# Sending normed rows to expert order during attention, and expert results back to token order

## Chip, cores and metric

One core of one Trainium2 chip runs the whole program. The metric is device time in microseconds of one execution. Three executions of the kernel before gave 2322.02, 2323.19 and 2325.17 us; their median is 2323.19 us.

## What is computed

A transformer layer with modulation (adaLN), over 4 sequences of 1024 tokens of width 256: causal attention with 16 query heads over 4 key/value heads of 128, then a mixture of 32 experts, of which each token uses the 4 with the largest router probabilities.

```python
h = _layernorm(x) * (1 + ca) + sa
x = x + ga * attention(h, Wq, Wk, Wv, Wo, head_scale)        # 4 x 1024 tokens, causal, rotary
h = _layernorm(x) * (1 + cb) + sb
probs = softmax(h @ router_w.T); rw, sel = top_k(probs, 4); rw = rw / sum(rw)
out = sum over the 4 chosen experts e of rw_e * (silu(h @ gate_w[e].T) * (h @ up_w[e].T)) @ down_w[e].T
x = x + gb * out
```

Everything is float32; the attention's products run as three passes over a high and a low part.

## The kernel before

**Three blocks.** `prepare` (the first 62 us) loads constants and weights, splits the weights into high and low parts and computes the modulation. `attention` is one block of five instruction streams. `experts` is the mixture: a loop over 160 tiles of 128 rows, then the combination of the four results of each token.

**A planner sets the order.** `jobs()` lists the work of each engine as (what, key, time it takes, what it needs, landing), in units of 10 ns, and `plan()` gives each engine a fixed order. It always takes the job with the smallest (time at which it can start, key). A job that needs nothing can start at once on an idle engine, whatever its key. `("copy up", 0)`, a 3 MB copy of expert weights from DRAM to DRAM, is such a job of SP. Each engine then runs its stream strictly in that order.

**The second norm and the router** belong to the last query-group of each batch, 8 tiles of 128 tokens. For each tile: `add_out` on POOL (L1049, L1051) completes the attention's row in `ysum`, `row_stats2` and `row_rstd2` give the moments, `norm2` on ACT (L775) writes the normed row into `hrow`, a ring of 2, `turn_h` and `fill_logits` on PE and `find_top`, `set_hot`, `set_slots` on DVE give for each token four experts and its rank among the rows of each. `shift2` on POOL (L1085, L1087) modulates `hrow` in place; `store_h` on SP (L501) writes it to DRAM as `h2`, in token order. `norm2` waits for the store of two tiles before. `scatter` on POOL (L1093) writes the token's number, 4 bytes, into the table `idtab` in DRAM at the slot given by expert and rank: four indirect DMAs for each tile, 128 in all. SP also loads `xagain` (L486) and exchanges halves of the projected rows for the rotary embedding (`swap`, L507 and L508), and ACT loads the expert weights (L801, L802) and the down weights (L808) near the end.

**The end of attention.** The totals of each expert give the table of experts `etab` and of offsets `offtab`. POOL leaves the block when all scatters have landed; a barrier follows.

**The loop over 160 tiles.** `stepped` unrolls 16 steps. SP loads the 128 token numbers of a tile (`ids`, L1423). POOL gathers the rows by them from `h2` (`xg`, L1441, a ring of 8). PE turns them (L1473), multiplies by gate and up (L1482), turns the product (L1490) and multiplies by down (L1497). DVE copies the result into `y` (L1565), a ring of 8, and ACT stores two tiles at a time (L1524) into `ydram`, in expert order. Ahead of its part of the loop DVE computes, in `place_batch`, where in `ydram` each token's four results will lie (L1539 to L1550).

**The combination.** For each of 32 tiles of tokens POOL issues four indirect gathers from `ydram` (`yg`, L1451). ACT scales the first (L1532), DVE adds the other three (L1576), multiplies by the gate (L1579) and adds `x_all` (L1583). SP stores four tiles at a time (L1431). SP loads `x_all` (L1427, four DMAs of 1 MB) when its own part of the loop is through, some eight steps ahead of PE.

Of the kernel before, what the change touches and what calls it, by code (L numbers as in the profile page):

```python
# [5 lines left out]
ALU = mybir.AluOpType  # L6
# [7 lines left out]
P = 128  # L14
# [20 lines left out]
ID_TILES = NTOK * E // P  # L35
PLACE_STEPS = 15
WPIECES = 4
GU = E * 2 * FI
FU = 8
LU = 2 * FU  # L40
STORE_LAG = 4
CU, STORED, POS_STEPS = 8, 4, 6
# [52 lines left out]
def jobs():  # L95
# [35 lines left out]
    for b in range(B):  # L131
# [17 lines left out]
        for t in range(T):  # L149
# [8 lines left out]
            add("ACT", ("norm2", b, t), key, 33, [("rstd2", b, t), later(at >= 2, "store h", *two), later(at >= 2, "turn h", *two)])  # L158
# [3 lines left out]
            add("SP", ("store h", b, t), lazy, 30, [("shift2", b, t)], 180)  # L162
# [5 lines left out]
            add("DVE", ("slots", b, t), lazy, 80, [("rank", b, t)])  # L168
            for j in range(TOPK):
                add("POOL", ("scatter", b, t, j), lazy, 126, [("slots", b, t), later(b == B - 1 and t >= T - 2, "shift2", b, T - 1)])  # L170

    add("SP", ("copy up", 0), BEGIN[2 * T], 300, [])
    for k in range(WPIECES):
        add("ACT", ("experts", k), BEGIN[TILES], 20, [("rot low", PROJ[-1], UNITS - 1), ("copy up", 0)])
    for k in range(WPIECES):
        add("ACT", ("down", k), BEGIN[TILES] + 1000, 10, [("turn", TILES - 1, T - 1)])
# [123 lines left out]
def attention(nc, x, wq, wk, wv, wo, hscale, c, wmod, cos, sin, ident, causal, rows_dram, modp, wsplit, wosplit, x1, ident_sb,  # L300
              router, tri, iota_e, ebase, tokens, m_col, gu, gu_copy, dn, h2, idtab, w4_all, slot_all, at_all, iota_sb, ebase_sb, runsum, ones, moved, etab, offtab, room_split, room_plain, room_probs):
    with ExitStack() as ctx:
# [3 lines left out]
        def sem(name):  # L306
# [24 lines left out]
        hrow = sb("hrow", [P, 2, D])  # L331
# [3 lines left out]
        tok = sb("tok", [P, B * T], U32)  # L335
# [5 lines left out]
        top = sb("top", [P, 8])  # L341
        esum = sb("esum", [P, B * T])
# [28 lines left out]
                probs, wbuf, wobuf, kbuf, vbuf, qbuf, cos_sb, sin_sb, causal_sb, identb_sb, hs_sb, mhalf, eps, minus, ident_sb, rows_dram, modp,  # L371
                xacc, raw, swapped, rot, ysum, s_ps, ring, o_ps, wsplit_stored,
                pt, idtab, router, tri, iota_e, ebase, tokens, rwt, tri_sb, iota_sb, ebase_sb, tok, ones, runsum, w4_all, slot_all, at_all, m_col, m_at, ebase_b)
# [6 lines left out]
        h_stored = [sem("h_stored0"), sem("h_stored1")]  # L380
# [14 lines left out]
        scattered = sem("scattered")  # L395
# [41 lines left out]
        up_copied = sem("up_copied")  # L437
        spare = rot[:].rearrange("p u c -> p (u c)")
        each = lambda k, n=1: spare[:, k * E:(k + n) * E]
        totals, padded, ntiles, ones_e, upto, first = (each(k) for k in range(6))  # L440
# [4 lines left out]
        rows_of = spare[0:1, 14 * E:14 * E + 2 * NSLOT_TILES].rearrange("p (k m) -> p k m", k=2)  # L445
        packed = spare[0:1, 14 * E + 2 * NSLOT_TILES:14 * E + 3 * NSLOT_TILES].rearrange("p (k w) -> p k w", k=PACK)
# [30 lines left out]
        def _(sp):  # L477
# [21 lines left out]
            def store_h(b, t):  # L499
                sp.wait_ge(shift_steps, 2 * (b * T + t + 1))  # L500
                sp.dma_start(h2[b, t * P:(t + 1) * P, :], hrow[:, t % 2]).then_inc(h_stored[t % 2], 16)  # L501

# [17 lines left out]

            for step, *which in ORDER["SP"]:
# [4 lines left out]
                elif step == "reload":  # L526
                    reload(*which)
                elif step == "again":
                    load_again(*which)
                elif step == "store":  # L530
                    store_x1(*which)
                elif step == "mod":
                    load_mod(*which)
                elif step == "store h":
                    store_h(*which)
                elif step == "copy up":
                    sp.dma_start(gu_copy, gu[0]).then_inc(up_copied, 16)
            for g in range(2):
                sp.wait_ge(x1_stored[g], 16 * B)
                sp.wait_ge(h_stored[g], 16 * B * T // 2)  # L540
# [1128 lines left out]
```

## Time and profile before

| | us |
|---|---|
| median of three runs | 2323.19 |
| the profiled execution, its own time | 2322.65 |
| its span, first to last instruction | 2320.8 |
| PE busy | 1973.1 |
| DVE busy | 1515.0 |
| ACT busy | 1230.0 |
| POOL busy | 1202.6 |

The profile is of one execution. Its slices cut the span into 40 equal parts; a digit is the busy share in tenths. The granted clock of PE is given in tenths, or as a fraction of 2.4 GHz. DMA share is the mean busy share of the 16 DMA engines. The engine sequencers (SPq, ACTq) show the issuing of DMAs: their durations are what the issue held the sequencer, not the transfer.

### The profile page before, as it was taken

Reading aid. Unit: us, or ns where it says so; the run is one execution under the profiler, and the core shown is the slowest. Engines: PE = TensorE matmul, PEld = TensorE weight load, DVE = VectorE, ACT = ScalarE, POOL = GpSimd, SP = SyncE. Lnnn points to the kernel's source line nnn. Section 1 sums busy time; section 2 is a strip of 40 time slices with the busy share of each in tenths; the row PEclk is TensorE's granted clock in tenths of the full one; section 3 lists DMA queues with packets and bytes.
Section 4 is the critical chain, followed back from the end, with each engine's and each line's share of the span. In section 5 each row is a group of like instructions: output and inputs, shape, how many; then the busy total and the mean of one; then the engine's idle time right before and its main releaser. Section 6 shows DMA issues by size and latency. Waiting matters only on the chain. (4 is left out here: it accounts for less than half of the span.)

```text
span 2320.8 us, 40758 instructions
## 1 busy us (share of the span) xinstructions
PE 1973.1 (85%) x12005; PEld 1668.5 (72%) x12006; DVE 1515.0 (65%) x3041; ACT 1230.0 (53%) x2923; POOL 1202.6 (52%) x1351
## 2 busy tenths in 40 slices
PE   4499999999999999999999999999998679997000
PEld 3388888888888887888888877888886467776000
DVE  4277777787776768877677777677777654443344
ACT  1365555766555566656555766556565434443010
POOL 0443343688343338853342777343347555553776
PEclk8599999999999999999999999999999879999555
DMA  8421212323121214131221214121216345558443
GB/s 299 157 73 24 73 29 68 90 60 101 24 71 26 69 37 101 46 89 28 64 78 24 83 40 100 24 73 23 72 32 146 75 122 161 162 159 204 118 129 115
DMA packets 132276, 201.39 MB, mean 87 GB/s; under 512 B 43220, under 2 KB 94292, under 8 KB 126808
## 3 DMA queue, kind: packets, MB, share of 16 engines
q1 hardware_dynamic: 90824, 130.98, 20.5%
q0 software_dynamic: 17920, 37.84, 6.5%
q10 hardware_dynamic: 23360, 30.41, 4.3%
q8 instruction: 91, 1.49, 0.3%
q14 instruction: 81, 0.66, 0.1%
HBM read 112.57 MB, written 47.79 MB: 69 GB/s over the span
## 5 line engine op out<-in xcount | busy, mean ns | idle before, releaser
L1018 POOL TENSOR_TENSOR room_plain<-room_plain 128x512 f32<-128x512 f32 x160 | 206.4, 1290 | 587.7 <-DMA room_plain<-room_plain 587.6
L732 ACT ACTIVATE room_probs<-banks,negmax 128x896 f32<-128x896 f32 (+7 forms) x512 | 380.1, 744 | 202.8 <-DVE negmax L860 201.5
L866 DVE TENSOR_TENSOR pt<-banks,pt 128x512 fp32r<-128x512 f32 x576 | 388.1, 685 | 133.7 <-ACT pt L740 130.1
L740 ACT CAST pt<-banks 128x512 fp32r<-128x512 f32 x576 | 331.7, 589 | 195.7 <-PE o_ps L551 111.0
L860 DVE TENSOR_REDUCE negmax<-banks 128x1 f32<-128x896 f32 (+7 forms) x512 | 379.0, 752 | 76.9 <-PE banks L606 71.6
L615 PE MATMUL banks<-ident_sb,room_probs 128*128 128x128 f32 x2304 | 315.5, 274 | 2.0 <-ACT room_probs L732 1.9
L549 PE MATMUL banks<-kbuf,qbuf 128*128 128x512 f32 (+3 forms) x768 | 280.6, 365 | 17.2 <-POOL qbuf L1031 13.5
L615 PEld LDWEIGHTS banks<-ident_sb,room_probs 128*128 128x128 f32 x2304 | 266.6, 141 | 31.8 <-ACT room_probs L732 3.2
L549 PE MATMUL o_ps<-pt,vbuf 128*128 128x512 f32 x576 | 258.7, 449 | 22.7 <-DVE pt L866 21.6
L550 PE MATMUL banks<-kbuf,qbuf 128*128 128x512 f32 (+3 forms) x768 | 265.7, 346 | 0.0
L551 PE MATMUL banks<-kbuf,qbuf 128*128 128x512 f32 (+3 forms) x768 | 265.6, 346 | 0.0
L894 DVE SCALAR_TENSOR_TENSOR ysum<-banks,rrow,ysum 128x256 f32<-128x256 f32 x480 | 231.1, 482 | 20.7 <-PE banks L551 2.7
L551 PE MATMUL o_ps<-pt,vbuf 128*128 128x512 f32 x576 | 227.3, 395 | 0.0
L550 PE MATMUL o_ps<-pt,vbuf 128*128 128x512 f32 x576 | 227.1, 394 | 0.0
L549 PE MATMUL banks<-room_split 128*128 128x512 f32 (+1 forms) x576 | 210.1, 365 | 4.9 <-POOL room_split L1065 4.9
L1025 POOL TENSOR_TENSOR rot<-rot,room_plain 128x512 f32<-128x512 f32 x160 | 205.7, 1285 | 14.4
L1441 POOL DMA_INDIRECT xg<-h,ids x160 | 152.7, 954 | 114.0 <-PE bank L1473 55.2
L551 PE MATMUL banks<-room_split 128*128 128x512 f32 (+1 forms) x576 | 199.4, 346 | 0.0
L550 PE MATMUL banks<-room_split 128*128 128x512 f32 (+1 forms) x576 | 199.1, 346 | 0.0
L1031 POOL TENSOR_TENSOR qbuf<-rot,qbuf 128x512 fp32r<-128x512 f32 x128 | 164.9, 1289 | 62.1 <-ACT qbuf L723 62.1
L549 PEld LDWEIGHTS banks<-kbuf,qbuf 128*128 128x128 f32 x768 | 146.7, 191 | 43.5 <-POOL qbuf L1031 16.9
L854 DVE TENSOR_TENSOR rot<-banks,room_plain 128x512 f32<-128x512 f32 x160 | 110.2, 688 | 94.7 <-ACT room_plain L715 86.4
(182 smaller groups left out, 4281.5 us busy)
## 6 DMA issues: line engine op xcount, KB each, us to landing
room_plain<-room_plain SPq DMA_DIRECT2D x320, 128.0 KB, 2.3
room_split<-wsplit SPq DMA_DIRECT2D x15, 1536.0 KB, 6.9
ydram<-y ACTq DMA_DIRECT2D x80, 256.0 KB, 2.6
wobuf<-wosplit SPq DMA_DIRECT2D x15, 1024.0 KB, 8.9
room_plain<-in_L_attn_x_dram SPq DMA_DIRECT2D x8, 512.0 KB, 3.9
xagain<-in_L_attn_x_dram SPq DMA_DIRECT2D x32, 128.0 KB
h<-hrow SPq DMA_DIRECT2D x32, 128.0 KB
x<-ysum SPq DMA_DIRECT2D x8, 512.0 KB, 4.0
```

What stands on the lines that cost most here:

```text
L549: pe.matmul(out, a(0), w(0), start=start, stop=False)
L550: pe.matmul(out, a(0), w(1), start=False, stop=False)
L551: return pe.matmul(out, a(1), w(0), start=False, stop=stop)
L615: last = pe.transpose(into[:, h * P:(h + 1) * P], turned_from(n, h, j * P, (j + 1) * P), ident_sb[:])
L732: act.activation(turned_from(n, h, 0, w), scored(s, 0, w), ACT.Exp, bias=negmax[:, s % 8:s % 8 + 1], scale=1.0, accum_out=lsum[:, n % 4, h ...
L740: act.copy(pt[:, a % 2, 0, :], bank("turn", n, j)).then_inc(pthi_done, 1)
L860: dve.tensor_reduce(negmax[:, s % 8:s % 8 + 1], scored(s, 0, w), AX_X, ALU.max, negate=True).then_inc(max_done, 1)
L866: dve.tensor_tensor(pt[:, a % 2, 1, :], bank("turn", n, j), f32(pt[:, a % 2, 0, :]), ALU.subtract).then_inc(pt_emptied, 1)
L894: dve.scalar_tensor_tensor(out=t, in0=y, scalar=r, in1=t, op0=ALU.mult, op1=ALU.add).then_inc(sum_done, 1)
L1018: pool.tensor_tensor(swapped[:, r % 2, :], swapped[:, r % 2, :], sin_sb[:, c * CW:(c + 1) * CW], ALU.mult).then_inc(sin_done, 1)
L1025: pool.tensor_tensor(rot[:, r % 2, :], rot[:, r % 2, :], swapped[:, r % 2, :], ALU.add).then_inc(rot_done, 1)
L1031: pool.tensor_tensor(rot_dest(p, unit, 1), rot[:, r % 2, :], f32(rot_dest(p, unit, 0)), ALU.subtract).then_inc(rotlo_done, 1)
```

## The change

- **The region of each expert** in `idtab` has 4224 slots, 128 of them ahead of the first rank, plus 4096 spare slots at the end: 139264 slots in all. The tiles of an expert are aligned to its last row, so its first tile begins among the 128 leading slots.
- **`h_slots`**, a tensor in DRAM with one row for each slot, takes the place of `h2`. POOL's new step `send` writes each of `hrow`'s rows to its four slots by four indirect DMAs (128 x 1 KB each, 128 DMAs in all). `hrow` is a ring of 4, and `norm2` waits for the sends of four tiles before. `store_h` goes.
- **Pads.** Two DMAs on ACT's queue (`pads`) write zero rows over the leading slots of each expert and over the spare slots: 128 x 32 rows of 1 KB each, 4.2 MB for each DMA. `norm2` of the first tile waits for both. The job needs nothing.
- **Queues.** `copy up` moves from SP to ACT; the loads of the expert and down weights move from ACT to SP.
- **`idtab`** holds 4 x token + j instead of the token, and is filled beforehand from an input with the numbers of dump rows.
- **The end of attention** has three more small steps on DVE, and POOL doesn't wait for the scatters to land. In the last batch the sends of the last two tiles are ordered behind the last `shift2`, and the scatters of the last three tiles behind the last send.
- **The loop.** SP loads 128 successive rows of `h_slots` straight into `xg`, and then `ids`, a ring of 16. POOL scatters each tile's `y` to `ydram` in token order by an indirect DMA. `y` is `hrow`, a ring of 4: DVE's copy waits until the scatter of four tiles before has landed. `place_batch` goes.
- **The combination.** SP loads each tile's 4 x 128 rows by one DMA of 512 KB, 4 KB to a partition, into a ring of 8. POOL does the last two of the five additions and products; ACT issues the stores.

```diff
+REGION = NTOK + P
+SLOTS = E * REGION + E * P
+NH = 4
...
-            add("ACT", ("norm2", b, t), key, 33, [("rstd2", b, t), later(at >= 2, "store h", *two), later(at >= 2, "turn h", *two)])
+            add("ACT", ("norm2", b, t), key, 33, [("rstd2", b, t), later(at >= NH, "send", (at - NH) // T, (at - NH) % T, TOPK - 1), ("pads", 0)])
...
-            add("SP", ("store h", b, t), lazy, 30, [("shift2", b, t)], 180)
...
+            soon = b == B - 1
             for j in range(TOPK):
-                add("POOL", ("scatter", b, t, j), lazy, 126, [("slots", b, t), later(b == B - 1 and t >= T - 2, "shift2", b, T - 1)])
-
-    add("SP", ("copy up", 0), BEGIN[2 * T], 300, [])
+                add("POOL", ("send", b, t, j), lazy + (0 if soon else 3000), 126, [("slots", b, t), ("shift2", b, t), later(soon and t >= T - 2, "shift2", b, T - 1)])
+            for j in range(TOPK):
+                add("POOL", ("scatter", b, t, j), lazy + (1000 if soon else 10000), 126, [("slots", b, t), later(soon and t >= T - 3, "send", b, T - 1, TOPK - 1)])
+
+    add("ACT", ("pads", 0), BEGIN[T], 80, [])
+    add("ACT", ("copy up", 0), BEGIN[2 * T], 40, [])
     for k in range(WPIECES):
-        add("ACT", ("experts", k), BEGIN[TILES], 20, [("rot low", PROJ[-1], UNITS - 1), ("copy up", 0)])
+        add("SP", ("experts", k), BEGIN[TILES], 500, [("rot low", PROJ[-1], UNITS - 1), ("copy up", 0)])
...
+                elif step == "copy up":
+                    act.dma_start(gu_copy, gu[0]).then_inc(up_copied, 16)
+                elif step == "pads":
+                    act.dma_start(h_slots[0:E * REGION].rearrange("(e r) d -> r e d", e=E)[0:P],
+                                  hrow[0][:].rearrange("p (o d) -> p o d", o=1).broadcast_to([P, E, D])).then_inc(pads_set, 16)
+                    act.dma_start(h_slots[E * REGION:].rearrange("(e r) d -> r e d", e=E),
+                                  hrow[0][:].rearrange("p (o d) -> p o d", o=1).broadcast_to([P, E, D])).then_inc(pads_set, 16)
...
+            def send(b, t, j):
+                at = b * T + t
+                pool.wait_ge(slot_steps, 3 * at + 2)
+                pool.wait_ge(shift_steps, 2 * (at + 1))
+                pool.sem_inc(scatter_go, 1)
+                pool.indirect_dma_start(h_slots, bass.IndirectOffsetOnAxis(ap=slot_all[:, at, j:j + 1], axis=0),
+                                        hrow[t % NH][:], None).then_inc(sent[t % NH], 16)
...
-            pool.wait_ge(scattered, 16 * B * T * TOPK)
...
         @block.sync
         def _(sp):
...
+            def step(m, r, edge):
+                u = r % FU
+                off = sp.value_load(offtab[0:1, bass.ds(m, 1)], min_val=0, max_val=SLOTS - P)
+                if not edge or m >= FU:
+                    sp.wait_ge(x_turned, m - FU + 1)
+                    sp.sem_inc(sp_go, 1)
+                if edge and m == 0:
+                    for n in range(NH):
+                        sp.wait_ge(sent[n], 16 * TOPK * B * T // NH)
+                sp.dma_start(xg[u][:], h_slots[bass.ds(off, P), :]).then_inc(gathered[u], 16)
+                if edge and m == 0:
+                    sp.wait_ge(scattered, 16 * B * T * TOPK)
+                if not edge:
+                    sp.wait_ge(y_sent[r % NH], (m - r) * (16 // NH) - 16 * (LU // NH - 1 - r // NH))
+                    sp.sem_inc(sp_go, 1)
+                sp.dma_start(ids[r][:], idtab[bass.ds(off, P), :]).then_inc(id_loaded[r], 16)
             stepped(sp, step)
...
+            for n in range(NH):
+                sp.wait_ge(y_sent[n], 16 * (M // NH))
+            for t in range(B * T):
+                if t >= CU:
+                    sp.wait_ge(summed, (t - CU + 1) * (TOPK - 1))
+                sp.dma_start(yg[:, t % CU], y_rows[t]).then_inc(y_loaded[t % CU], 16)
 
         @block.gpsimd
         def _(pool):
...
+            def step(m, r, edge):
+                pool.wait_ge(id_loaded[r], (m - r) + 16)
+                pool.wait_ge(y_copied, m + 1)
+                pool.sem_inc(send_go, 1)
+                pool.indirect_dma_start(ydram, bass.IndirectOffsetOnAxis(ap=ids[r][:], axis=0), y[r % NH][:], None).then_inc(y_sent[r % NH], 16)
             stepped(pool, step)
...
+                pool.tensor_tensor(acc[:, u, :], acc[:, u, :], gb[:, t // T, :], ALU.mult).then_inc(gated, 1)
+                pool.wait_ge(gated, t + 1)
+                pool.tensor_tensor(x_all[:, t, :], x_all[:, t, :], acc[:, u, :], ALU.add).then_inc(added, 1)
...
         @block.vector
         def _(dve):
...
-            for b in range(B):
-                place_batch(b)
             stepped(dve, step, 3)
```

## Rows read from the trace of the kernel before

**Rows 1.** The page: slices of PE.

```profile
PE   4499999999999999999999999999998679997000
```

**Rows 2.** Stretches: window, length, busy by engine, clock, DMA share, GB/s.

```profile
104.00:1756.00 1652.00, 1608.38 (x9993) 1365.30 (x9992) 1219.06 (x2304) 1018.17 (x2268) 845.75 (x948) 0.99 0.22 58
480.00:600.00 120.00, 115.75 (x734) 97.77 (x733) 94.56 (x212) 75.17 (x176) 94.00 (x121) 1.00 0.28 74
...
2140.00:2321.00 181.00, 0.00 (x0) 0.00 (x0) 73.86 (x160) 16.24 (x32) 127.94 (x128) 0.50 0.41 122
```

**Rows 3.** Groups of instructions of the combination, from 2140 us: busy, mean ns, idle before.

```profile
L1451 POOL DMA_INDIRECT yg<-ydram,pos_all x128 | 127.9, 1000 | 64.1 <-issue 38.7 <-DMA ydram<-y 25.4
L1532 ACT ACTIVATE cacc<-yg,w_all 128x256 f32<-128x256 f32 x32 | 16.2, 508 | 160.5 <-DMA yg<-ydram,pos_all 160.5
```

**Rows 4.** Chain of waits and timeline at both ends of the combination.

```profile
2139.77 5.39 DMA ydram<-y
...
2315.03 1.53 DVE L1576 SCALAR_TENSOR_TENSOR cacc<-yg,w_all,cacc 128x256 f32<-128x256 f32 x3 [2.80 <-ACT cacc L1532]
```

**Rows 5.** DMA issues: KB each, median us from issue to landing.

```profile
yg<-ydram,pos_all POOLq DMA_INDIRECT x128, 2.8
room_plain<-in_L_attn_x_dram SPq DMA_DIRECT2D x8, 512.0 KB, 3.9
out_dram<-x_all SPq DMA_DIRECT2D x8, 512.0 KB, 3.7
room_plain<-room_plain SPq DMA_DIRECT2D x320, 128.0 KB, 2.3
```

**Rows 6.** Short stretches with much DMA, columns as in rows 2.

```profile
30.00:40.00 10.00, 7.83 (x21) 3.55 (x19) 7.27 (x7) 0.56 (x1) 0.00 (x0) 1.00 1.03 345
2113.00:2145.00 32.00, 23.48 (x125) 18.88 (x123) 9.96 (x30) 10.53 (x42) 4.72 (x5) 0.89 0.96 257
```

**Rows 7.** The page's DMA queue of ACT: packets, MB, share of 16 engines.

```profile
q10 hardware_dynamic: 23360, 30.41, 4.3%
```

**Rows 8.** Timeline of SP's first three `x_all` loads: start, us.

```profile
2113.78 1.90 SPq L1427 DMA_DIRECT2D x_all<-x  x2
2115.72 14.35 SPq L1427 DMA_DIRECT2D x_all<-x  x1
```

**Rows 9.** Timeline of the start of attention.

```profile
63.90 0.96 SPq L481 DMA_DIRECT2D room_plain<-in_L_attn_x_dram  x2
66.39 0.65 SPq L537 DMA_DIRECT2D gu_copy<-in_gate_up_dram  x1
71.66 0.60 ACT L752 ACTIVATE z<-room_plain,rstd 128x256 f32<-128x256 f32 x1 [19.23 <-POOL rstd L1061]
85.68 0.51 SPq L507 DMA_DIRECT2D room_plain<-room_plain  x1
```

**Rows 10.** Timeline of POOL, DVE and PE at the end of attention and the loop's start.

```profile
1843.07 0.72 POOL L1087 TENSOR_TENSOR hrow<-hrow,mod 128x256 f32<-128x256 f32 x1
1852.89 0.95 POOL L1093 DMA_INDIRECT idtab<-tok,slot_all  x1 [0.30 <-issue]
1858.40 1.23 DVE L1539 TENSOR_TENSOR hots<-at_all,iota_sb 128x1024 f32<-128x1024 uint32 x1 [3.98 <-PEq L302]
1865.15 0.69 PE L1473 MATMUL bank<-ident_sb,xg 128*128 128x128 f32 x2 [13.82 <-DMA xg<-h,ids]
1869.15 0.63 PE L1473 MATMUL bank<-ident_sb,xg 128*128 128x128 f32 x2
1875.97 0.45 PE L1490 MATMUL bank<-ident_sb,act_out 128*96 128x128 f32 x1 [4.91 <-DVE act_out L1559]
```

**Rows 11.** Timeline of ACT in the last batch.

```profile
1783.00 0.60 ACT L775 ACTIVATE hrow<-ysum,rstd 128x256 f32<-128x256 f32 x1 [6.66 <-issue]
```

**Rows 12.** DMA issues from 2112 to 2146 us, columns as in rows 5.

```profile
ydram<-y ACTq DMA_DIRECT2D x9, 256.0 KB, 8.7
```

**Rows 13.** Loop, 200 us of it, ACT's copies L1509 alone: busy, count, clock, DMA share, GB/s.

```profile
1900.00:2100.00 200.00, 45.83 (x123) 1.00 0.58 161
```

More of the change, by code:

```diff
@@ L437, in attention @@
         up_copied = sem("up_copied")
+        pads_set = sem("pads_set")
         spare = rot[:].rearrange("p u c -> p (u c)")
         each = lambda k, n=1: spare[:, k * E:(k + n) * E]
-        totals, padded, ntiles, ones_e, upto, first = (each(k) for k in range(6))
+        totals, padded, ntiles, ones_e, upto = (each(k) for k in range(5))
         padded_i = each(6, 2).bitcast(mybir.dt.int32).rearrange("p (o e) -> p o e", o=2)
@@ L533, in _ @@
                     load_mod(*which)
[L534 to L537, printed above, removed]
+                elif step == "experts":
+                    load_experts(*which)
+                elif step == "down":
+                    load_down(*which)
+            sp.wait_ge(experts_loaded, 16 * 3 * WPIECES)
             for g in range(2):
                 sp.wait_ge(x1_stored[g], 16 * B)
-                sp.wait_ge(h_stored[g], 16 * B * T // 2)
             sp.wait_ge(w_loaded, 16 * (B * KV - 1))
@@ L832, in _ @@
                     weigh(*which)
-                elif step == "experts":
-                    load_experts(*which)
-                elif step == "down":
-                    load_down(*which)
-            act.wait_ge(experts_loaded, 16 * 3 * WPIECES)
         @block.vector
@@ L1009, in _ @@
             placed(dve.tensor_tensor(w, w, esum[:].rearrange("p (t o) -> p t o", o=1).broadcast_to([P, B * T, TOPK]), ALU.mult))
-            placed(dve.tensor_tensor(first, upto, ntiles, ALU.subtract))
-            placed(dve.scalar_tensor_tensor(out=moved[:], in0=first, scalar=float(P), in1=ebase_sb[:], op0=ALU.mult, op1=ALU.subtract))
         @block.gpsimd
@@ L1348, in experts @@
         sem = lambda name: ctx.enter_context(nc.semaphore(name))
-        ids = [sb(f"ids{u}", [P, 1], U32) for u in range(FU)]
+        ids = [sb(f"ids{u}", [P, 1], U32) for u in range(LU)]
         xg = [sb(f"xg{u}", [P, D]) for u in range(FU)]
@@ L1427, in _ @@
                 sp.dma_start(x_all[:, b * T:(b + 1) * T], x1[b:b + 1].rearrange("o (t p) d -> p (o t) d", p=P)).then_inc(x1_loaded[b], 16)
-            for t in range(0, B * T, STORED):
-                b, i = divmod(t, T)
-                sp.wait_ge(added, t + STORED)
-                sp.dma_start(out[b:b + 1, i * P:(i + STORED) * P, :].rearrange("o (t p) d -> p (o t) d", p=P), x_all[:, t:t + STORED, :]).then_inc(stored, 16)
-            sp.wait_ge(stored, 16 * B * T // STORED)
+            for n in range(NH):
+                sp.wait_ge(y_sent[n], 16 * (M // NH))
@@ L1526, in _, with store_out @@
-            stepped(act, step, STORE_LAG)
+            stepped(act, step, 2)
+            def store_out(t):
+                b, i = divmod(t, T)
+                act.wait_ge(added, t + STORED)
+                act.dma_start(out[b:b + 1, i * P:(i + STORED) * P, :].rearrange("o (t p) d -> p (o t) d", p=P), x_all[:, t:t + STORED, :]).then_inc(stored, 16)
             for t in range(B * T):
                 u = t % CU
-                act.wait_ge(y_gathered[u], 16 * TOPK * (t // CU + 1))
+                act.wait_ge(y_loaded[u], 16 * (t // CU + 1))
@@ L1553, in step @@
-            def step(m, u, edge):
+            def step(m, r, edge):
+                u = r % FU
                 if not edge or 1 <= m < M + 1:
```

263 lines of the change are left out of this document (108 added, 155 removed).

## The prediction

> **What bounds the kernel now.** I read the slices first, then the busy time by stretch, and then, for each stretch in which PE rests, the chain of waits and the timeline. The slices show PE at nine tenths from about 110 to 2140 us, with two gaps: the start, and a tail in which it does nothing at all [rows 1]. Through most of attention PE is busy 1608.4 of 1652 us, POOL 845.8 [rows 2]: PE bounds that stage, POOL has room. The last 181 us hold no PE work; POOL is busy 127.9 us of them [rows 2], all of it in 128 gathers that follow one another at 1000 + 300 ns, while ACT waits 160.5 us for their data [rows 3]. The DMA engines are busy only 0.41 of that stretch [rows 2]. So POOL's issuing bounds the combination, not the bytes. The loop takes one tile in 200 / 123 = 1.63 us with PE as its bound and DMA at 0.58 [rows 13]. The median is 2.4 us above the profiled span of 2320.8; the sum below is made on the span, and the 2.4 us stay.
>
> **The combination.** Before, it lasts from the landing of the last `y` at 2139.77 + 5.39 = 2145.2 [rows 4] to the end of the span, 175.6 us. After, three things can set its pace, for each of 32 tiles:
>
> - DVE: three sums, 1.53 us [rows 4], some 1.6 with waits.
> - POOL: two elementwise steps on 128x256. `shift2` has just this form and takes 0.72 [rows 10], so 1.45 and about 1.65 with the waits between them.
> - DMA: 524 KB in and 131 KB of output out, 655 KB. The trace moves 345 GB/s with large pieces and a full queue, and 257 GB/s where 1 KB rows on several queues compete [rows 6]. That is 1.90 or 2.55 us.
>
> The new loads have pieces of 4 KB on one queue, so I take 1.90, and DMA is the bound. The first tile lands 3.9 us after its issue, as a 512 KB load does [rows 5]; 31 more follow at 1.90, 58.9; the last then needs 0.51 on ACT [rows 3], 1.53 on DVE, 1.45 on POOL, some 0.9 of waits and 3.7 for its store [rows 5], 8.1 together. Sum 70.9, which is 104.7 less than before. Bounds: at POOL's 1.65 it is 63.2 (112.4 less), at 2.55 it is 91.1 (84.5 less).
>
> **The start of attention.** `pads` needs nothing, and a job that needs nothing is put at the front of its stream, as `copy up` was issued at 66.39 us although its key is that of the seventeenth tile [rows 9]. So ACT begins the block with two DMAs of 4096 rows of 1 KB each, ahead of the first `center`, which ran at 71.66 [rows 9]. What does issuing them cost ACT? The nearest row is SP's loading of `x_all`: two DMAs of 1024 rows go out in 1.9 us, and the third holds the sequencer for 14.35 us [rows 8]; a queue seems to hold some 2000 pieces of 1 KB and the issuer waits for the rest. By that ACT is free only when 8192 - 2100 rows, 6.2 MB, have drained, and the 1 MB of `x` and some small loads with them, 7.4 MB. ACT's queue moved 30.41 MB at 4.3% of the span [rows 7], 305 GB/s when busy: 24.3 us. ACT enters at about 64, so its first step runs at 89, 17 later. Then 2 MB of pads and `copy up` still run beside the first exchanges (2.3 us each when undisturbed [rows 5]), which began at 85.68, after `copy up` [rows 9]: 3 us more. PE bounds what follows, so the 20 us stay. Lower bound 3 us, if the issue holds nobody and only the loads of `x` are slowed. Upper bound 37: all 9.7 MB at 257 GB/s, 38 us, end at 102, 30 later, and 7 of slowed exchanges.
>
> The Trainium skill (DMA: Bandwidth & Descriptors, Queues, rings and completion order) says that each DMA engine takes turns between the queues it has work for, packet by packet. By that `x` on SP's queue isn't stuck behind the pads on ACT's; the delay would be that of the lower bound, unless the issue itself holds ACT. It has a rival below.
>
> **The rest of attention.** 128 sends of 0.95 + 0.30 us, as the scatters [rows 10], are 160 us more of POOL, which has 806 us idle there [rows 2]. At a change of batch POOL is busy 94 of 120 us, and PE loses 4 [rows 2]; 32 sends add 40 and spill into the next stretch. The planner gives the rotary steps the earlier key, so each waits at most for one send, 1.25 us, in a lead of several. Without this cover 40 us would come up three times. I put +4 for it in all. In return `norm2` no longer waits for a store queued behind the experts' weights; ACT stood 6.66 us for that [rows 11]; with a ring of 4 it waits for sends of an earlier batch. I put -4. The exchange of queues puts `xagain` behind 6.3 MB on SP's queue, 18 to 25 us at the two rates above; it is issued two tiles ahead, which about covers that, so nothing, and what is left of it is in the upper bound. Together 0, bounds -5 and +8. Removing 32 stores from SP costs or gains nothing, as SP mostly waits.
>
> **From attention to the loop.** After the last `shift2` at 1843.8 POOL issued 8 scatters, the last begun at 1852.89 [rows 10]. Now 8 sends and 12 scatters follow: 20 x 1.26 = 25.2, to 1869.0. Before, the next block began at 1858.40 [rows 10], which is 1.8 for the landing after issue (2.8 from issue [rows 5], less 1.0) and 2.7 for the barrier; the landing is no longer waited for, so the block begins at 1871.7. SP loads `xg` directly, a 1.1 us start and 2.3 us to land [rows 5], so PE begins at 1875.2 instead of 1865.15 [rows 10]. But before, having turned its third tile at 1869.15, PE was stopped until 1875.97 by `place_batch` on DVE [rows 10]. That is gone. Three tiles take 5 us at the loop's pace and more at the low clock after the rest, so the fourth is turned at 1881 or 1882, 5 to 6 later than before, with the clock's recovery a little nearer. I take +5 (0 to +9): `place_batch`'s 17 us were hidden half under the gathers, and the longer POOL tail eats the rest.
>
> **The loop.** PE's work is unchanged. POOL's scatter costs what the gather did. SP issues two DMAs a tile. New is the ring of 4: the copy of tile q waits for the landing of q - 4, so there are 4 x 1.63 = 6.5 us for POOL's issue and landing. The gather lands in 2.8 [rows 5]; with 1.3 of waiting and issue that is 4.1, so it holds. At the end, while `x_all` loads, a store of `y` needed 8.7 [rows 12]; those ten tiles will wait longer than with a ring of 8. +3 (0 to +10).
>
> **Sum.** -104.7 + 20 + 0 + 5 + 3 = -76.7: a span of 2244.1, a time of 2246.5.
>
> **The rivals.**
>
> - *The pads hold nobody.* Start +3 instead of +20: 2230. The turn-taking of the queues speaks for it; the 14.35 us against.
> - *DMA is slower in the combination.* At 257 GB/s the tail gains 84.5: 2267. For it: loads and stores are mixed and come from DRAM. Against: large pieces.
> - *POOL lags at the changes of batch.* If the sends cover POOL fully there, 7 us for each of three changes and the last batch's chain: 2267. For it: 94 of 120 already. Against: POOL's idle time on either side.
> - *The ring of four binds the loop*, and the kernel is slower. If issue and landing take L, a tile takes L / 4. From 6.5 us on it costs, and it cancels the 76.7 when L / 4 = 1.63 + 79.7 / 160 = 2.13, L = 8.5. With L at 8.7, as in the busy stretch [rows 12], plus 1.25 of issue, a tile takes 2.49: 138 - 3 more, 2381. Against it: the loop's DMA share is 0.58, and 2.8 us for a gather. The Trainium skill (DMA: Bandwidth & Descriptors, Anatomy of one DMA) says that most of a DMA's fixed time is the receipt of its last write, surprisingly long above all when it writes to DRAM; the gathers here wrote to on-chip memory. No row shows a scatter's landing in full load.
>
> **Chances.** As forecast 0.43; pads free 0.22; slow DMA 0.15; POOL lag 0.11; ring of four 0.05; something else, on either side, 0.04. The range takes in the first four with the bounds of their terms: from 2212 (start +3, tail at POOL's pace, the rest at its middle gives 2222, and the small terms at their lower ends 10 less) to 2284 (start +37 gives 2264, and half of the tail's 20). The far ends of several terms together are the 2 in 10 outside. A measurement of this kernel can't tell less than about 0.2%, 4.6 us, from no change. Faster by more than that 0.94, within it 0.01, slower 0.05.
>
> **What the new profile would show.** Tail: no indirect DMA, DMA share near 1, POOL's two steps some 1.9 us apart; if DMA is below 0.8 and POOL back to back, the pace is POOL's. Start: two issues of ACT at 64 us, the second long, and the first L752 near 89; if it is near 72, the pads are free. End of attention: 20 indirect DMAs behind the last `shift2`. Loop: DVE's copies of `y` without a wait for `y`'s landing, PE at 1.63 us for a tile; a wait in most steps is the ring. The forecast falls if the landing of a scatter takes over 6 us in the loop, or if issuing the pads takes ACT far more than its queue's drain.

## The result and the profile after

The kernel after takes 2287.31 us (median of four runs, 2284.62 to 2289.57), the kernel before in the same comparison 2324.18 (2322.02 to 2331.23): a ratio of 0.9847, interval 0.9828 to 0.9866. It is 37 us faster. The forecast was 2246.5 with a range of 2212 to 2284: the side was right, but the saving was half of what was forecast and the time lies 3.3 us above the range. The profiled run took 2284.62 with a span of 2282.8.

The page of the kernel after, slices of PE, and the chain that ended last:

```profile
PE   4289999999999999999999999999999818888830
...
SPq 9%; issue 4%; DVE 3%; DMA 1%; PE 1%; ACT 0%; POOL 0%; POOLq 0%; ACTq 0%; DVEq 0%
SPq L1413 3%; DVE cacc L1565 3%; SPq L1426 2%; SPq L1420 2%; DMA ydram<-hrow,ids 1%; PE bank L1486 1%; DMA xg<-h_slots 0%; PE bank L1501 0%; PE bank L1477 0%; DMA yg<-ydram 0%; SPq L1416 0%; SPq L1415 0%; SPq L1425 0%; ACT xt L1514 0%; PE bank L1494 0%
```

Against [rows 1] the tail without PE work has shrunk from three slices to one, but in the slices of the expert loop PE has gone from 9 to 8. And SPq, the sequencer of SyncE, leads the chain: an engine which the prediction costed at nothing.

**Start of attention.** Timeline of ACT, the two pads (L832, L834), `copy up` (L830) and the first `center` (L769), with DVE's statistics and POOL's last step on which `center` depends:

```profile
63.62 0.48 ACTq L832 DMA_DIRECT2D h_slots<-hrow  x1
64.13 12.98 ACTq L834 DMA_DIRECT2D h_slots<-hrow  x1
68.90 1.41 DVE L903 BATCH_NORM_STATS2 stats<-room_plain 128x6 f32<-128x256 f32 x4 [13.84 <-DMA room_plain<-in_L_attn_x_dram]
72.39 0.20 POOL L1061 TENSOR_TENSOR rstd<-rstd 128x4 f32<-128x4 f32 x1
77.15 11.59 ACTq L830 DMA_DIRECT2D gu_copy<-in_gate_up_dram  x1
88.79 0.60 ACT L769 ACTIVATE z<-room_plain,rstd 128x256 f32<-128x256 f32 x1 [36.66 <-issue]
```

The second pad's issue holds ACT for 12.98 us, and that of `copy up` for 11.59 more. What `center` needs is ready at 72.6: `x` was there, and ACT was not. `center` begins at 88.79, 17.1 later than at 71.66 [rows 9] (17 was forecast), and the first exchange at 102.82, also 17.1 later than at 85.68 [rows 9].

**End of attention.** The last `shift2` begins at 1843.14, against 1843.07 [rows 10]: all 17 us were given back on the way. Then come the 20 indirect DMAs, one every 1.26 us. Timeline of POOL, SP and PE around the entry into the loop:

```profile
1868.13 0.96 POOL L1101 DMA_INDIRECT idtab<-tok,slot_all  x1 [0.30 <-issue]
1878.37 0.38 SPq L1420 DMA_DIRECT2D xg<-h_slots  x1
...
1880.50 0.69 PE L1477 MATMUL bank<-ident_sb,xg 128*128 128x128 f32 x2 [28.32 <-DMA xg<-h_slots]
```

PE begins at 1880.50, 15.4 later than 1865.15 [rows 10]. POOL's queue ends as forecast, but from there to the first work of the next block it takes 8 to 9 us, where 2.7 were assumed. What lies there is POOL's last instruction of the block, a DRAIN, for which the others wait at the barrier. Its row of the kernel before, then of the kernel after (duration in ns, three times, and start):

```profile
L302 POOLq DRAIN  x1: 1284/1284/1284, 1856.8 to 1856.8; - x1
```

```profile
L306 POOLq DRAIN  x1: 21130/21130/21130, 1855.9 to 1855.9; - x1
```

In the kernel before POOL reaches it with its scatters landed: it takes 1.28 us and ends 4.3 us after the last issue. In the kernel after POOL reaches it with indirect DMAs still to be issued, and it ends at 1877.01, 7.9 us after the last one.

**The loop and the combination**, by stretches (columns as in rows 2):

```profile
1900.00:2100.00 200.00, 171.14 (x927) 131.47 (x926) 67.55 (x205) 80.10 (x309) 98.74 (x103) 0.99 0.46 135
2210.00:2240.00 30.00, 0.00 (x0) 0.00 (x0) 28.97 (x44) 9.22 (x19) 22.99 (x28) 0.50 1.00 369
```

The loop: POOL's 103 instructions are the scatters of 103 tiles in 200 us, 1.94 us each, against 1.63 [rows 13]; PE is busy 171 of 200 us. Here are the missing microseconds. From PE's first step to the landing of the last result it was 1865.15 to 2145.2, 280.0 us; now it is 1880.50 to 2205.2, 324.7 (the last scatter is issued at 2199.45 and lands 5.72 later). The combination: DVE is busy 29.0 of 30 us, so DVE bounds it, with the DMA engines full beside it. It lasts 2205.2 to 2282.8, 77.6 us, against 175.6 before.

Sum of the changes: attention 0, its end to the loop +15.4, loop +44.7, combination -98.0, together -37.9; the spans differ by 38.0.

What the loop waits for, from the chain of waits of the kernel after between 1950 and 1960 us (start, us, what), one step of SP:

```profile
1952.28 0.33 SPq L1426
...
1952.75 0.27 SPq L1413
1953.05 0.15 SPq L1413
1953.20 0.05 issue
...
1953.52 0.33 SPq L1420
...
1954.09 0.33 SPq L1426
```

The 10 us hold nothing but SP's own instructions: the load of the tile's offset into a register (0.27 to 0.52) with its check (0.15), then two DMA issues of 0.33 each, and a gap of 0.03 to 0.05 at each instruction and semaphore step. This step takes 1.81 us (1952.28 to 1954.09); over 1900 to 2100 us the mean is 1.94, and there the chain is SP's instructions and their gaps to more than nine tenths, the rest mostly PE's matmuls and landings of `xg`.

### The profile page after: what moved, and what is told of

Its sections match the earlier page's. It is cut to its first block and busy times, and to the rows that moved or that the text cites. A ratio compares the mean times of both kernels' runs of the same rounds, so it can differ in the third digit from the quotient of the medians.

```text
span 2282.8 us, 41320 instructions
## 1 busy us (share of the span) xinstructions
PE 1984.7 (87%) x12005; PEld 1660.8 (73%) x12006; DVE 1487.0 (65%) x2952; ACT 1230.2 (54%) x2923; POOL 1256.8 (55%) x1416
## 5 line engine op out<-in xcount | busy, mean ns | idle before, releaser
L632 PE MATMUL banks<-ident_sb,room_probs 128*128 128x128 f32 x2304 | 310.7, 273 | 3.8 <-DVE ysum L898 3.3
L566 PE MATMUL banks<-kbuf,qbuf 128*128 128x512 f32 (+3 forms) x768 | 281.6, 367 | 15.1 <-POOL qbuf L1031 11.2
L1444 POOL DMA_INDIRECT ydram<-hrow,ids x160 | 153.4, 959 | 177.9 <-DVE hrow L1557 144.5
L1551 DVE TENSOR_TENSOR act_out<-bank,sig 128x96 f32<-128x96 f32 x160 | 41.2, 258 | 230.8 <-ACT sig L1518 216.4
```

Source lines behind the costliest of these rows:

```text
L566: pe.matmul(out, a(0), w(0), start=start, stop=False)
L632: last = pe.transpose(into[:, h * P:(h + 1) * P], turned_from(n, h, j * P, (j + 1) * P), ident_sb[:])
```

## The experiments

In these comparisons the kernel before takes 2308 to 2312 us, not 2324; the kernel after was run again beside them for that reason.

**The kernel after again, and the kernel before again.**

> The changed kernel unchanged, as the control for the others of this call and for the earlier call, whose kernel before took 2310 us instead of 2324. All theories: its ratio to the kernel before stays at 0.985, and the stages (the first centring step at 89 us, the loop at 1.94 us for a tile, 78 us of combination) keep their lengths.

> The kernel before unchanged, one look for its profile on this chip. If the difference between chips lies in the last batch of attention, as the variant with four places suggests (its last modulation ended at 1833 where the first profile had 1843), this profile has the last modulation at 1833 and the rest equal to the first.

After: 2283.65 us (2277.54 to 2288.23), ratio 0.9878, interval 0.9857 to 0.9900. Before: 2308.83, span 2307.0. So the saving is 25 us here, and of the 37 some 12 belong to the first comparison alone; why the kernel before took longer there is open. The last `shift2` of the kernel before begins at 1833.87 here, 9 us earlier than in the first profile; that of the kernel after at 1846.22. Of the start's 18.1 us then 5.7 are given back, not all. I place them by ACT's copies of the attention output, one for each of 128 row tiles: before to after, tile 28 to 36 takes 115.7 and 108.6, 60 to 68 115.5 and 108.0, 92 to 100 116.7 and 114.5; in the long stretches ahead of each it loses some 3 us (36 to 60: 310.8 and 314.5). The largest part of the gain, 17 us, is at the three changes of batch. Another 6 us are gained from tile 100 to the last copy (369.2 and 363.1), but 7 are lost again from there to the last `shift2` (11.2 and 18.4).

By the same cuts as above the changes are +12.3 for attention, +16.8 from its end to the loop, +47.7 for the loop and -97.4 for the combination, -20.6 together, as the spans of these two profiles differ (2307.0 and 2286.4; the latter is of the slowest of the four runs). The terms behind attention stay within 3 us of the first ones.

**The index loads moved from SP to ACT.**

```diff
 # sp, step(m, r, edge)
-    sp.wait_ge(y_sent[...], ...); sp.sem_inc(sp_go, 1)
-    sp.dma_start(ids[r][:], idtab[bass.ds(off, P), :])...
 # act, ahead of its step
+    off = act.value_load(offtab[0:1, bass.ds(m, 1)], ...)
+    act.wait_ge(y_sent[...], ...); act.sem_inc(ids_go, 1)
+    act.dma_start(ids[r][:], idtab[bass.ds(off, P), :])...
```

> The changed kernel with the loads of ids in the loop issued by ACT, which reads the offset itself, instead of SP. Theory 1 (SP's sequencer, with one register load and two DMA issues for each tile, is the bound of the loop: 1.94 us for a tile): SP's part falls under 1.5 us, a tile takes 1.63 to 1.7 us again, and the time is 2235 to 2250. Rival (the ring of four results, that is the landing of the scatters, holds the loop): a tile still takes 1.9 or more and the time stays within 5 us of 2287.

2246.37 us (2244.90 to 2250.72), ratio 0.9730, interval 0.9714 to 0.9746. The loop (stretch as above):

```profile
1900.00:2100.00 200.00, 183.89 (x1035) 149.24 (x1033) 69.61 (x230) 80.32 (x345) 110.02 (x116) 1.00 0.53 152
```

116 tiles, 1.72 us each, just above the 1.63 to 1.7 expected, and PE is busy 184 of 200 us again. From 1950 to 1960 us the chain is now PE's matmuls, 98% of it. Against the kernel after run again, in another comparison, that is 37 us less, or 34 by the ratios 0.9730 and 0.9878. The 0.09 us left to 1.63 probably lies with ACT, whose sequencer now has some 17% of the chain from 1900 to 2100 us; this was not tried.

**The offset read twice by SP.** The reverse: the same load of the register with its check, one time more, and nothing else.

```diff
             def step(m, r, edge):
                 u = r % FU
                 off = sp.value_load(offtab[0:1, bass.ds(m, 1)], ...)
+                off = sp.value_load(offtab[0:1, bass.ds(m, 1)], ...)
```

> The kernel after with one edit: SyncE's step of the expert loop reads its tile's offset from the table twice instead of once, which changes nothing of what is computed and adds no transfer and no wait. In the chain of waits of the kernel after, from 1950 to 1960 us, one step of SyncE has a register load and its checks of about 0.27 + 0.15 us and the gaps of 0.03 to 0.05 us between their instructions, 0.5 to 0.6 us together; steps follow each other every 1.94 us. Theory (SyncE's own instructions set the pace of the loop): a tile takes 2.4 to 2.55 us instead of 1.94, 78 to 83 steps from 1900 to 2100 us instead of 103, and the time rises by 75 to 100 us, from about 2284 to 2360 to 2385. Rival (SyncE mostly waits for another engine and its instructions lie beside those waits): a tile stays within 0.1 us of 1.94 and the time within 16 us of 2284.

2372.49 us (2371.74 to 2378.19), ratio 1.0274, interval 1.0256 to 1.0291, 89 us above the kernel after run again, in another comparison, or 91 by the ratios.

```profile
1900.00:2100.00 200.00, 150.76 (x713) 106.74 (x713) 52.18 (x158) 62.26 (x238) 76.33 (x80) 0.94 0.35 105
```

80 tiles, 2.50 us each: 0.56 us more a tile, the whole of the added instructions; 160 times that is 90 us. An engine that merely waited would have hidden them. The two experiments together show that SP's instructions set the loop's pace. The Trainium skill (DMA: Bandwidth & Descriptors, Latency and other measured facts) puts the floor of such a load at about 600 ns and says that the compiler unrolls to amortize it. The trace shows less for the load alone, 0.26 to 0.28 us in most steps and up to 0.54; with its check and gaps it cost 0.56 in this run.

**The pads in eight pieces, issued by SP between the exchanges.**

```diff
-    add("ACT", ("pads", 0), BEGIN[T], 80, [])
-    add("ACT", ("copy up", 0), BEGIN[2 * T], 40, [])
+    for k in range(PADS):
+        add("SP", ("pads", k), BEGIN[T], 80, [("swap", PROJ[-1], k // 2)])
+    add("SP", ("copy up", 0), BEGIN[2 * T], 100, [("swap", PROJ[-1], PADS // 2)])
```

> The changed kernel with the pads cut into eight DMAs of 1 MB (1024 rows each) and issued, with copy up, by SP behind the exchanges of the first five units, so that nothing stands at the front of ACT's stream. Theory 1 (the pads cost the 17 us by which the first centring step is late, and the time that attention gives back later, some 4 to 5 us at each change of batch, has another cause): the first centring step runs near 72 instead of 88.8, the last modulation of normed rows ends near 1827 instead of 1843.9, and the time is 2270, that is 17 below the changed kernel's 2287.3. Rival (attention has slack that swallows a late start): the first step is early, but the last modulation stays near 1843 and the time is within 4 us of 2287.

2271.82 us (2268.25 to 2272.68), ratio 0.9831, interval 0.9815 to 0.9848. The first `center` is back at 71.52, and the last `shift2` comes at 1829.03, where the kernel with the index loads moved has it at 1840.68 in the same comparison: 17 us taken from the start leave 11.7 at the end of the stage, and the time is 11 to 12 us below the kernel after run again. So the pads and `copy up`, which this edit moves together, did delay the whole stage; the gain at the changes of batch only covered it.

**Both of these.**

> The changed kernel with both repairs: the pads in eight pieces on SP and the loads of ids on ACT. If the start of attention and the loop are separate terms of the sum, the two gains add: 11 to 14 us for the pads and 28 for the ids below the control of this call, 2231 to 2236 if the control is at 2274. If one hides in the other, less than 35 us in all.

2231.85 us (2231.82 to 2231.97), ratio 0.9663, interval 0.9647 to 0.9679, 51.8 below the kernel after in the same comparison. The last `shift2` is 19.0 earlier (1827.18), the last scatter of the loop 53.1 (2149.87 against 2203.01), so 34 come from the loop. The gain expected, 39 to 42 us, was some 10 too small; both parts show in full.

**What gave time back in attention.** Three candidates were tried. First a ring of four for `hrow` in the kernel before, so that `norm2` waits for a store four tiles back:

```diff
-        hrow = sb("hrow", [P, 2, D])
+        hrow = sb("hrow", [P, 4, D])
 # norm2: waits for the store of tile at - 4
```

> The kernel before with one change: the ring of normed rows has four places, and the norm waits for the store of four tiles before, instead of two. Theory 1 (at each change of batch, ACT and with it PE stood behind this wait, which is what the changed kernel gains 16 to 17 us by in attention): the last modulation ends near 1828 and the time is 2306 to 2310. Rival (the gain comes from elsewhere: SP without the stores, the copy and the exchanged queues, or simply another order from the planner): within 5 us of 2323.

2308.27 us, ratio 0.9997, interval 0.9987 to 1.0007, tiles 28 to 36 in 116.0 us as ever. The time lies in the band of theory 1 only because the kernel before itself takes 2309.94 in this comparison. The ring's wait cost nothing. Next, the kernel after with the row stores put back on SP:

```diff
+            add("SP", ("store h", b, t), lazy, 30, [("shift2", b, t)], 180)
 # norm2: waits for the store of tile at - 4, too
```

> The changed kernel with one thing given back: SP again stores each tile's normed rows to a tensor in DRAM, in token order, which nothing reads, and the norm also waits for the store of four tiles before. Theory 1 (the store, waiting on SP for POOL's modulation, holds up the exchanges and loads queued behind it, and that is what the changed kernel gains 15 us by at the changes of batch): the last modulation ends 10 to 15 us later than in the control and the time is 10 to 15 above it. Rival (the planner's other order, or the queues exchanged between SP and ACT): within 4 us of the control.

2288.35 us, ratio 0.9906, interval 0.9890 to 0.9923, and the stretches at 108.3 and 108.3 us: the stores weren't it either. The last `shift2` is 2 us earlier than in the kernel after, so the time's 4.7 us don't come from that stage; the intervals of the two ratios overlap, and if the 4.7 are real their cause is open. Then the late key of the index scatters, given to the kernel before:

```diff
-                add("POOL", ("scatter", b, t, j), lazy, 126, ...)
+                add("POOL", ("scatter", b, t, j), lazy + (0 if b == B - 1 else 10000), 126, ...)
```

> The kernel before with one number of its planner changed: the index scatters of the first three batches get a key 10,000 later, as in the kernel after, so that they fall behind the urgent work of the batch change. The row stores, the ring of two and everything behind the attention stage stay as in the kernel before. Measured so far, from output row-tile 28 to 36 (ScalarE's copy of the attention output), and likewise 60 to 68: 115.5 to 117.2 us in three profiles of the kernel before and of the kernel before with a ring of four, 108.0 to 108.6 in seven kernels of the form after, among them the one that stores its rows as well. Theory (the place of the index scatters in GpSimd's queue at a batch change is what cost the kernel before these us): 28 to 36 and 60 to 68 fall to 108 to 110 us, 92 to 100 from 116.7 to about 114.5, the last shift of the attention stage comes 10 to 17 us earlier, and the time falls from about 2309 to 2292 to 2300 (ratio 0.993 to 0.996). Rival (it was another part of the plan, such as the order of ScalarE's second norm behind the row stores): these stretches stay at 115.5 to 117 us and the ratio within 0.998 to 1.002.

2310.56 us, ratio 1.0004, interval 0.9992 to 1.0015. Tiles 28 to 36 fall to 111.8, but 60 to 68 stay at 115.6, and the last `shift2` is at 1835.46. The key explains some 4 of the 7 us at the first change and nothing at the second, and no time was gained: neither case of the expectation holds in full. Its reverse, the kernel after with all scatters at the early key:

```diff
-  ... ("send", b, t, j), lazy + (0 if soon else 3000), 126, ...
+  ... ("send", b, t, j), lazy, 126, ...
-  ... ("scatter", b, t, j), lazy + (1000 if soon else 10000), 126, ...
+  ... ("scatter", b, t, j), lazy + (1000 if soon else 0), 126, ...
```

> The kernel after with the reverse edit: row scatters and index scatters of every batch keep the early key that the index scatters of the kernel before have. Theory (the late key gave the attention stage its us back): the stretches 28 to 36 and 60 to 68 of output row-tiles rise from 108.0 to 108.6 us to 115 us or more, since twice as many scatters now compete, and the time rises by 12 to 25 us over the about 2284 of the kernel after, to 2296 to 2309. Rival (the late key is worth nothing): the stretches stay at 108 to 109 us and the time is within 4 us of 2284.

2414.16 us (2411.58 to 2422.15), ratio 1.0457, interval 1.0426 to 1.0489: 130 us slower than the kernel after run again, in another comparison, or 134 by the ratios, five to ten times the 12 to 25 us expected. Stretch of tiles 28 to 36 (columns as in rows 2):

```profile
500.00:656.00 156.00, 123.48 (x689) 100.34 (x688) 98.25 (x210) 75.27 (x174) 123.19 (x151) 0.88 0.26 76
```

156.7 us instead of 108.6, and 158.4 and 156.3 at the other two changes of batch. In the kernel after, the sends cost nothing that shows at the changes of batch only because the planner may put them off; at the early key sends and index scatters together cost 48, 50 and 42 us at the three changes (this edit moves both). The rotary steps wait behind them: ACT's `qbuf` waits 21.4 us in that stretch for POOL's `rot`, in one case 10.2. What gives the kernel after its 7 us at the first two changes of batch stays open. The ring and the stores are excluded, the key alone gives half of it at one change; and with `copy up` back on SP, in the kernel with the pads in eight pieces, the stretches are still 108.4 and 108.0, so that exchange is not it either. The rest of the planner's order was not tried by itself.

**The combination with the two elementwise steps on DVE.**

```diff
-                pool.tensor_tensor(acc[:, u, :], acc[:, u, :], gb[:, t // T, :], ALU.mult)...
-                pool.tensor_tensor(x_all[:, t, :], x_all[:, t, :], acc[:, u, :], ALU.add)...
+                dve.tensor_tensor(acc[:, u, :], acc[:, u, :], gb[:, t // T, :], ALU.mult)...
+                dve.tensor_tensor(x_all[:, t, :], x_all[:, t, :], acc[:, u, :], ALU.add)...
```

> The changed kernel with the gate's product and the final sum of the combination on DVE, as before the change, and POOL idle there. Theory 1 (DVE and POOL slow each other: 827 ns for a sum of 128x256 that took 486 alone): the sums take 486 ns again, a tile takes 3 x 0.49 + 2 x 0.42 + waits = 2.4 to 2.5 us, and the time is 2294 to 2300, 7 to 12 above the changed kernel although DVE has two more operations a tile. Rival (the sums are slow because of the DMA writing beside them): they stay near 0.8, a tile takes 3.3 us or more, and the time is 2320 or more.

2289.67 us (2287.24 to 2291.55), ratio 0.9915, interval 0.9898 to 0.9931, 6 us or, by the ratios, 8.5 above the kernel after run again, with intervals that just overlap. Groups of the combination, first of the kernel after, from 2215 us, then of this kernel:

```profile
L1565 DVE SCALAR_TENSOR_TENSOR cacc<-yg,w_all,cacc 128x256 f32<-128x256 f32 x88 | 60.3, 711 | 2.1
L1452 POOL TENSOR_TENSOR cacc<-cacc,gb 128x256 f32<-128x256 f32 x30 | 26.6, 886 | 11.1 <-DVE cacc L1565 11.1
L1454 POOL TENSOR_TENSOR x_all<-x_all,cacc 128x256 f32<-128x256 f32 x30 | 23.5, 782 | 2.4
```

```profile
L1557 DVE SCALAR_TENSOR_TENSOR cacc<-yg,w_all,cacc 128x256 f32<-128x256 f32 x84 | 40.5, 483 | 2.0
L1562 DVE TENSOR_TENSOR cacc<-cacc,gb 128x256 f32<-128x256 f32 x29 | 12.3, 425 | 1.2
```

With POOL idle, DVE's sum takes 483 ns instead of 711, while DMA still moves 332 GB/s between 2210 and 2240 us (0.95 of its time; 369 in the kernel after). So it isn't the transfers but POOL's work that slows DVE. The reverse holds too: POOL's steps take 886 and 782 ns beside DVE, where the same form took 720 [rows 10]. That fits a rule of the Trainium skill (SBUF — State Buffer, SBUF: two separate sides): the two engines share one pair of ports as an exclusive lock, which a DVE instruction with two on-chip inputs takes too, against a POOL instruction that reads on-chip memory. The trace agrees: the 88 sums take either 471 to 474 ns (29 of them) or 825 to 832 (59), some 350 more, and nothing between. Two long sums and a short one are the 2.12 us of a tile; with all five steps on DVE it is 3 x 0.483 + 2 x 0.425 = 2.30 and 2.35 with gaps, which is why it gains nothing.

**The last twelve index scatters moved into the expert stage**, on top of the kernel with both edits; ACT loads the first seven index tiles only at its step 7.

```diff
-                add("POOL", ("scatter", b, t, j), lazy + ..., 126, [...])
+                if not (soon and t >= T - LATE):
+                    add("POOL", ("scatter", b, t, j), lazy + ..., 126, [...])
 # experts, start of POOL: the 12 indirect DMAs that are left
```

> The kernel after with three edits: the pads in eight smaller transfers issued by SyncE between the exchanges, the index-tile loads and the register load that belongs to them issued by ScalarE (both as in the kernel that took 2231.85 us), and new: the twelve index scatters of the last three row-tiles, which stand behind the last row scatters on GpSimd's queue, are moved out of the attention stage to GpSimd's start of the expert stage, since the first row gathers do not need them; ScalarE loads the first seven index tiles only behind its step 7 of the loop. The twelve cost 12.6 us on GpSimd (1.05 us each). Theory (the stage's end waits for GpSimd's queue, and the some 8 us from the last scatter to the first register load of the expert stage are a fixed cost): the first gather comes 12 us earlier, the first result rows wait in their ring of four for no longer than now, and the time falls by 8 to 13 us to 2219 to 2224. Rival (the 8 us are the landing of the scatters, which now overlap too): 16 to 20 us, to 2212 to 2216. Rival (the first scatters of result rows come so late behind the twelve that the ring of four stalls the loop's first tiles): 0 to 4 us, 2228 to 2232.

2232.25 us (2229.62 to 2236.0), ratio 0.9668, interval 0.9643 to 0.9692: the same as without it. PE's first step comes 15.7 us earlier (1848.94 against 1864.60), but POOL's first result scatter only 5.2 (1867.70 against 1872.94), and the last one 1.1. POOL waits 6.3 us for the index tile and ACT stands 11.9 us in its step 7 until the scatters have landed, and PE with it. The third case of the expectation gives the time, by a wait on ACT rather than by the ring. Its 12.6 us for the twelve scatters was too little: at 1.26 us each they are 15.1, close to PE's 15.7. From the last send at 1837.65 to the next block's first indirect DMA at 1846.53 there are again 7.9 us of idle time on POOL, with the DRAIN ending 6.9 us after the last issue. So the twelve scatters don't make the long entry. It isn't a fixed cost either: in four profiles of the kernel before and its two variants, where POOL waits for the landings first, the DRAIN ends 2.8 to 4.3 us after the last issue, against 7.9 in eight profiles of the form after (5.5 in the one with the early keys). Whether that wait, put back, would shorten the entry was not tried.

## Why the prediction missed

The step that failed is the cost of SP's instructions in the loop, a term put at nothing. The parts in the order of the sum:

- *Combination* (-104.7, bounds -112.4 and -84.5): measured -98.0, inside the bounds. That the indirect gathers bound it and would be gone was right. That DMA would bound it was not. The pace is DVE's 2.12 us, not DMA's 1.90: the forecast priced DVE's sums at 1.53 and POOL's steps at 1.45 from rows in which the other engine was idle, and did not charge their meeting.
- *Start* (+20, of which 17 until `center`): 17.1 at `center` and at the first exchange. That the issue of the pads holds ACT was right, and the rival in which the pads hold nobody fell; but that the 17 came out is partly luck. The forecast had the pads, with the small loads beside them, hold ACT until 88 or 89, from a queue of some 2000 rows and 305 GB/s. They let it go at 77.11, and `copy up`, whose issue was put at nothing although it too moved to ACT, held it for the other 11.59 us. The turn-taking that the Trainium skill states (DMA: Bandwidth & Descriptors, Queues, rings and completion order) agrees with the trace: the loads of `x` on SP's queue were not stuck behind the pads, as DVE's statistics began at 68.90, against 67.92 in the kernel before, and POOL's last step for `center` ended at 72.59. It was the issue that held ACT. The 3 us for slowed exchanges did not come.
- *Rest of attention* (0, -5 to +8): -17 in the first comparison, -6 in the second. The forecast had a cover for the sends: the rotary steps come first by their key. The cover is real: without the late keys of sends and scatters the three changes take 48, 50 and 42 us more, where the forecast named 40 each. That the changes of batch would get shorter instead of longer was not foreseen, and only some of its possible causes are excluded.
- *To the loop* (+5, with PE starting 10 later): PE starts 15.4 later. POOL's 25.2 us of queue were right. The entry into the block was priced at 2.7 us from the gap of the kernel before, with 1.8 for the landing taken off as no longer waited for, and takes 8 to 9: the DRAIN behind indirect DMAs that had not been waited for is longer than wait and DRAIN together were (7.9 against 4.3 us). Of the stop of PE for `place_batch`, gone as forecast, nothing is seen in the time; SP's first loads of `xg` come 1.60 to 1.72 us apart, which is the loop's old pace already.
- *Loop* (+3): **this is the step that failed.** "SP issues two DMAs a tile" was costed at nothing, and the part on attention remarks that SP mostly waits. It was true of the kernel before, where SP issued one DMA a tile and read one register for two tiles; no sum over SP's instructions was made for the kernel after, where each tile has a register load with its check and two issues, 1.81 us and 1.94 on average against the 1.63 of PE. The trace of the kernel before had material for such a sum: its first eight loads of `ids`, from 1859.46, take 6.73 us, 0.84 a tile with half a register load in it, before another issue and another half load. Measured +44.7 between PE's first step and the last landing, of which moving one issue to ACT takes back 34 to 37; and a second register load adds 90. The ring of four, which got all of the attention, binds nothing: among DVE's waits from 1900 to 2100 us none is for a landing of `y`, and POOL waits 79.5 us for DVE there. Scatters land in 5.7 and 7.3 us at the end, while other loads run.

The miss against the sum: +44.7 - 3 in the loop, +10.4 at its entry, -17 - 3 in attention, +6.7 in the combination, 39 us in all. The 17 us that attention gave back were luck: without them the miss is 56. The upper end of the range, by its own words, is 2264 and half of 20, 2274, not 2284; the time lies above both.

## What to carry to other kernels

When a loop's step changes, add up what each engine's sequencer does in it, SyncE's included: register loads with their checks, DMA issues and the gaps between them. Here 0.56 us for a register load and 0.33 us for an issue made a seemingly idle engine the bound at a step of 1.63 us, and one issue moved to another queue brought back 34 to 37 us.

Large fills with small rows belong in pieces between the urgent transfers, from an engine that can afford to stand still, and what is issued behind them on the same queue stands still too; and where two engines are to work side by side out of the same memory, price them from a stretch in which both run.

## What the runs showed of the hardware

- Two DMAs of 4096 rows of 1 KB each hold the issuing engine: 0.48 us for the first, 12.98 for the second, and 11.59 for a third transfer behind them.
- SyncE's step of one register load and two DMA issues takes 1.94 us on average where it bounds the loop (1.81 in the step shown), and 2.50 with a second register load.
- DVE's three-operand sum on 128x256 takes 483 ns alone and 711 on average beside POOL's elementwise steps: 471 to 474 ns or 825 to 832, nothing between. POOL's steps go from 720 to 886 and 782.
- The DRAIN at the end of POOL's block ends 7.9 us after the last indirect DMA when POOL reached it with indirect DMAs not waited for (1868.13 + 0.96 to 1877.01), and the next block begins behind it. Where POOL had waited for the landings, it ends 4.3 us after the last one in the kernel before, and 2.8 in its second profile. No run here shows why.
